# Attention on two-part splits in the two 64-row halves of TensorE, with the value products copied out by ScalarE

**Trace summary.** How to read it: one execution, slowest core, us unless ns; L and a number is a source line. 1 busy time by engine, 2 the same in 40 slices (tenths; PEclk the granted TensorE clock), 3 DMA queues, 4 the chain that set the end, 5 groups by cost and what they waited for, 6 DMA issues and landing times.

```text
span 1112.0 us, 18582 instructions
## 1 busy us (share of the span) xinstructions
PE 1053.8 (95%) x6436; PEld 488.2 (44%) x6436; DVE 846.4 (76%) x1170; ACT 741.9 (67%) x1442; POOL 524.3 (47%) x514
## 2 busy tenths in 40 slices
PE   5998899999999999999999999999999999999996
PEld 4871122222222222222299999995222222222236
DVE  7879998888888888888755555556887888888315
ACT  5860466667777777777766566566777777777870
POOL 1440404903877776768300000003868888877800
PEclk9995799999999999999999999999999999999998
DMA  5637104051432534525056667667594964856306
GB/s 166 178 108 113 58 1 106 2 105 23 84 75 105 151 121 126 155 87 170 9 166 203 205 206 228 195 208 150 76 167 81 168 92 63 123 102 117 50 13 227
DMA packets 137113, 132.92 MB, mean 120 GB/s; under 512 B 32000, under 2 KB 120576, under 8 KB 137024
## 3 DMA queue, kind: packets, MB, share of 16 engines
q1 hardware_dynamic: 110384, 95.36, 33.0%
q0 software_dynamic: 25408, 35.97, 16.7%
q10 hardware_dynamic: 1232, 0.42, 0.1%
HBM read 73.59 MB, written 56.66 MB: 117 GB/s over the span
## 4 chain that ended last, share of the span: by engine, by line
PE 72%; DVE 14%; DMA 5%; ACT 4%; issue 3%; SPq 1%; DVEq 0%; ACTq 0%
PE psum L1160 18%; PE psum L1080 17%; PE psum L1194 17%; PE psum L263 16%; DVE qmax L850 8%; DMA ring<-xg 3%; ACT probs L739 3%; PE psum L1236 2%; PE psum L1256 1%; DMA attn_inv<-inv 1%; DVE stats L806 1%; DVE rest L860 1%; DVE xT_lo L837 1%; DMA XB<-x_in 0%; DMA attn_sum<-O_sb 0%
## 5 line engine op out<-in xcount | busy, mean ns | idle before, releaser
L739 ACT ACTIVATE probs<-psum 128x512 f32<-128x512 f32 x1024 | 551.2, 599 | 191.8 <-PE psum L1194 168.9
L850 DVE TENSOR_REDUCE qmax<-psum 128x1 f32<-128x1024 f32 x512 | 603.7, 1218 | 95.2 <-PE psum L1080 94.2
L1080 PE MATMUL psum<-KS,QS 96*128 96x512 bf16 x1024 | 319.4, 395 | 15.1 <-DVE qmax L850 13.3
L640 POOL DMA_INDIRECT XB<-yg,slots x128 | 198.0, 1547 | 275.2 <-DMA yg<-y_sb 227.5
L1194 PE MATMUL psum<-QS,KS 99*128 99x512 bf16 x1024 | 318.1, 385 | 2.0 <-ACT probs L739 1.2
L1160 PE MATMUL psum<-probs,V 128*32 128x512 f32 x2048 | 274.2, 607 | 4.1 <-ACT probs L739 1.9
L1194 PEld LDWEIGHTS psum<-QS,KS 99*128 99x128 bf16 x1024 | 94.5, 97 | 335.7 <-ACT probs L739 261.7
L1080 PEld LDWEIGHTS psum<-KS,QS 96*128 96x128 bf16 x1024 | 95.4, 99 | 117.8 <-DVE qmax L850 50.7
L626 POOL DMA_INDIRECT xg<-XB,slots x128 | 123.0, 961 | 42.1 <-issue 40.8
L998 DVE TENSOR_TENSOR fx_lo<-psum,fx_hi 128x512 fp32r<-128x512 f32 x72 | 49.7, 691 | 52.9 <-ACT fx_hi L748 52.8
L1160 PEld LDWEIGHTS psum<-probs,V 128*32 128x32 f32 x2048 | 40.6, 108 | 110.8 <-ACT probs L739 104.9
(11 more groups left out here) (204 smaller groups left out, 1075.1 us busy)
## 6 DMA issues: line engine op xcount, KB each, us to landing
ring<-xg SPq DMA_DIRECT2D x72, 260.0 KB, 3.0
yg<-y_sb SPq DMA_DIRECT2D x72, 256.0 KB, 2.1
QS<-q_parts SPq DMA_DIRECT2D x96, 128.0 KB
XB<-x_in SPq DMA_DIRECT2D x16, 512.0 KB, 5.7
attn_num<-O_sb SPq DMA_DIRECT2D x64, 64.0 KB
num_sb<-attn_num SPq DMA_DIRECT2D x8, 512.0 KB, 5.9
out<-XB SPq DMA_DIRECT2D x8, 512.0 KB, 8.1
q_parts<-part SPq DMA_DIRECT2D x8, 384.0 KB, 2.6
```

The lines of the kernel that those rows point to most:

```text
L640: pool.indirect_dma_start(XB[:, t, 0:D], None, yg[:, :], bass.IndirectOffsetOnAxis(slots[:, k, t:t + 1], 0), compute_op=ALU.add).then_inc( ...
L739: act.activation(probs[s % 2][:, r, :], banks[bank_of(u, p, n == NGRP - 1)][:, :], ACT.Exp, scale=SCALE).then_inc(exp_done, 1)
L850: dve.tensor_reduce(qmax[:, v:v + 1], psum[:, at:at + 2 * BANK], AX_X, ALU.max).then_inc(mx_read, 1)
L1080: last = pe.matmul(banks[bank + half], QS[p][0:KROWS, head, P * qt:P * (qt + 1)], KS[p][0:KROWS, BANK * half:BANK * (half + 1)], start=Tru ...
```

**Starting point.**

- median of 3 runs: 1111.95 us (1107.66 to 1112.74)
- profiled execution: 1114.03 us, span 1112.0 us
- TensorE busy in the span: 1053.8 us (95%)
- VectorE busy: 846.4 us (76%)
- ScalarE busy: 741.9 us (67%)
- GpSimd busy: 524.3 us (47%)
- chain that ended last, by engine: PE 72%, DVE 14%, DMA 5%, ACT 4%

**Reference program.**

```
xn  = layernorm(x)                          # x: 4 x 1024 x 256, float32
q   = xn @ Wq   (16 heads of 16)            # k, v: 4 heads of 16, each shared by 4 query heads
out = softmax(q k^T / 4) v                  # per batch and head, 1024 x 1024 scores
attention = out @ Wo
scores  = sigmoid(xn @ router.T); choice = scores + bias
keep the 2 best of 4 expert groups, the 4 best experts in them
w   = 2.5 * scores / sum(scores of the 4)
moe = sum over the 4 experts of w * (silu(xn @ wg.T) * (xn @ wu.T)) @ wd.T
result = x + attention + moe
```

**Patch.** Queries and keys are split into two parts in fp32r (ScalarE writes the first, VectorE the rest; the third part and GpSimd's part of it go). A stack has three part products, 48 rows, and two rows for the maximum. Rows 0 to 63 of the arrays hold query heads 0 and 2 of a group, rows 64 to 127 heads 1 and 3, with a copy of the keys in each half. A maximum's pair is now one product in each half; each is placed on its own beside a score that uses the other half. Maxima run 3 pairs ahead instead of 5, and the splitting chain of the maxima has three VectorE operations instead of four. The copies of the value products out of the bank (two per group) move from VectorE to ScalarE.

```diff
-Q_PARTS = (0, 0, 1, 1, 0, 2)
-K_PARTS = (0, 1, 0, 1, 2, 0)
+Q_PARTS = (0, 0, 1)
+K_PARTS = (0, 1, 0)
+HALF = 64
...
+    AHEAD = 3
+    SPREAD = 1.8
+    TURN_AT = 57
...
+        def max_at(v):
+            if v < AHEAD:
+                return TURN_AT + 2 + 2 * v
+            return 1 + 2 * int((v - AHEAD) * SPREAD / 2 + 0.5)
...
# ScalarE
+            def output(n, qb):
+                act.wait_ge(pv_done, STEPS * n + KT * (qb + 1) + PV0)
+                if n > 0:
+                    act.wait_ge(o_stored, 16 * 2 * REP * n)
+                act.activation(O_sb[:, qb, :], banks[7], ACT.Copy).then_inc(o_done, 1)
...
+                        if u == 5 and n > 0 and n != FFN_AT + 1:
+                            output(n - 1, 1)
+                        if u == REP * KT + 5:
+                            output(n, 0)
...
# VectorE
-                dve.tensor_reduce(qmax[:, v:v + 1], psum[:, at:at + 2 * BANK], AX_X, ALU.max).then_inc(mx_read, 1)
+                keys, pair = v % 2, v // 2
+                dve.tensor_reduce(qmax[:, keys, :, pair], psum[:, at:at + 2 * BANK].rearrange("p (h k) -> p h k", h=2),
+                                  AX_X, ALU.max).then_inc(mx_read, 1)
...
# TensorE
+            def half_product(m, v, bank, half):
+                keys, pair = v % 2, v // 2
+                head, qt = pair // KT, pair % KT
+                rows = slice(HALF * half, HALF * half + KROWS)
+                return pe.matmul(banks[bank + half], QS[m % RING][rows, head, P * qt:P * (qt + 1)],
+                                 KS[m % RING][rows, BANK * keys:BANK * (keys + 1)], start=True, stop=True)
...
+            def first_half(m, v):
+                pe.wait_ge(mx_read, PAIRS * m + v - 1)
+                if v == 1:
+                    pe.wait_ge(mrows_done, m)
+                half_product(m, v, pair_bank(v), 0)
+
+            def second_half(m, v):
+                half_product(m, v, pair_bank(v), 1).then_inc(mx_done, 1)
...
-            def beside(n, s, k):
-                begin, end = slot(s, k)
+            def beside(n, u):
                 if n + 1 < NGRP:
...
+                    for v in range(AHEAD, PAIRS):
+                        if u == max_at(v) + 1:
+                            second_half(n + 1, v)
+                    for v in range(AHEAD, PAIRS):
+                        if u == max_at(v):
+                            first_half(n + 1, v)
+                    if u == TURN_AT:
                         turn_maxima(n + 1)
...
-                        pe.matmul(banks[bank_of(u, p, last_group)], KS[p][0:KROWS + 3, P * kt:P * (kt + 1)],
-                                  QS[p][0:KROWS + 3, r, BANK * qb:BANK * (qb + 1)], start=True, stop=True).then_inc(st_done, 1)
-                        beside(n, s, r)
+                        rows = slice(HALF * (r % 2), HALF * (r % 2) + KROWS + MROWS)
+                        pe.matmul(banks[bank_of(u, p, last_group)], KS[p][rows, P * kt:P * (kt + 1)],
+                                  QS[p][rows, r // 2, BANK * qb:BANK * (qb + 1)], start=True, stop=True).then_inc(st_done, 1)
+                        beside(n, u)
```

More of the change, by code:

```diff
@@ L7 @@
 F32R = mybir.dt.float32r
-BF16 = mybir.dt.bfloat16
 I32 = mybir.dt.int32
@@ L42, in build_layer @@
     KROWS = NPART * HD
+    MROWS = 2
+    HEADS = REP // 2
     NGRP = NB * NG
@@ L69, in build_layer @@
     RW = D + 4
-    XGR = 5
+    XGR = 4
     YR = 4
@@ L78, in build_layer @@
     out_t = out.rearrange("b s d -> (b s) d").rearrange("(t p) d -> p t d", p=P)
-    q_parts = nc.dram_tensor("q_parts", [3, NB * D, SEQ], BF16, kind="Internal").ap()
-    k_parts = nc.dram_tensor("k_parts", [3, NB * KV, SEQ], BF16, kind="Internal").ap()
+    q_parts = nc.dram_tensor("q_parts", [2, NB * D, SEQ], F32, kind="Internal").ap()
+    k_parts = nc.dram_tensor("k_parts", [2, NB * KV, SEQ], F32, kind="Internal").ap()
     attn_num = nc.dram_tensor("attn_num", [NB * D, SEQ], F32, kind="Internal").ap()
@@ L101, in build_layer @@
         ident = sb("ident", [P, P], F32)
-        ident_bf = sb("ident_bf", [P, P], BF16)
         bias_sb = sb("bias_sb", [P, E], F32)
@@ L107, in build_layer @@
         pads = sb("pads", [P, E], U32)
-        zero32 = sb("zero32", [P, PAIRS], F32)
+        zeros = sb("zeros", [P, 2, PAIRS // 2], F32)
         wts = sb("wts", [P, TOPK, NT], F32)
@@ L128, in build_layer @@
         shift = sb("shift", [P, NT], F32, sa)
-        part = [sb(f"part_{j}", [P, 3, BANK], BF16, sa) for j in range(3)]
-        rest = [sb(f"rest_{j}", [P, BANK], F32, sa) for j in range(3)]
+        part = [sb(f"part_{j}", [P, 2, BANK], F32R, sa) for j in range(3)]
         logits = sb("logits", [P, NT, E], F32, sa)
@@ L167, in build_layer @@
         sb("room", [P, 2 * E * WE], F32)
-        KS = [sb(f"KS{p}", [P, SEQ], BF16) for p in range(RING)]
+        KS = [sb(f"KS{p}", [P, SEQ], F32R) for p in range(RING)]
         V = [sb(f"V{p}", [P, KT, 2 * HD], F32) for p in range(RING)]
[L171 to L174, removed]
+        qmax = sb("qmax", [P, 2, 2, PAIRS // 2], F32)
+        negmx = sb("negmx", [P, 2, PAIRS // 2], F32)
+        mtile = sb("mtile", [P, P], F32)
+        mparts = mtile[:, 0:MROWS * PAIRS].rearrange("p (h a q) -> p h a q", h=2, a=MROWS)
+        mrows = sb("mrows", [MROWS * PAIRS, P], F32)
         O_sb = sb("O_sb", [P, QB, BANK], F32)
-        QS = {p: sb(f"QS{p}", [P, REP, SEQ], BF16) for p in range(RING) if p != FFN_AT % RING}
+        QS = {p: sb(f"QS{p}", [P, HEADS, SEQ], F32R) for p in range(RING) if p != FFN_AT % RING}
         bb = ExitStack()
         probs = [sb(f"probs{p}", [P, REP, BANK], F32, bb) for p in range(2)]
-        QS[FFN_AT % RING] = sb(f"QS{FFN_AT % RING}", [P, REP, SEQ], BF16, bb)
+        QS[FFN_AT % RING] = sb(f"QS{FFN_AT % RING}", [P, HEADS, SEQ], F32R, bb)
         bb.close()
-        spare = probs[1][:, :, :].rearrange("p r t -> p (r t)").bitcast(BF16)
         parts = [[part[j][:, :, :] for j in range(3)],
-                 [a.rearrange("p (i t) -> p i t", i=3) for a in
-                  (spare[:, 0:3 * BANK], spare[:, 3 * BANK:6 * BANK],
-                   O_sb[:, :, :].rearrange("p q t -> p (q t)").bitcast(BF16)[:, 0:3 * BANK])]]
+                 [probs[1][:, 0:2, :].bitcast(F32R), probs[1][:, 2:4, :].bitcast(F32R), O_sb[:, :, :].bitcast(F32R)]]
         fx_hi = [sb(f"fx_hi{p}", [P, KC, 2 * P], F32R) for p in range(2)]
@@ L205, in build_layer @@
         qk_done, vr_done, vr_read = sem("qk_done"), sem("vr_done"), sem("vr_read")
-        p1_done, rest_done, p2_done, p3_done = sem("p1_done"), sem("rest_done"), sem("p2_done"), sem("p3_done")
+        p1_done, p2_done = sem("p1_done"), sem("p2_done")
+        ones_done = sem("ones_done")
         parts_stored = [sem("parts_stored0"), sem("parts_stored1")]
@@ L282, in store_parts @@
                     dst, row = (q_parts, D * (n // 2) + P * j) if j < 2 else (k_parts, KV * (n // 2))
-                    for done in (p1_done, p2_done, p3_done):
-                        sp.wait_ge(done, 3 * n + j + 1)
+                    sp.wait_ge(p1_done, 3 * n + j + 1)
+                    sp.wait_ge(p2_done, 3 * n + j + 1)
                     sp.dma_start(dst[:, row:row + M, BANK * (n % 2):BANK * (n % 2 + 1)].rearrange("i p t -> p i t"),
-                                 parts[n % 2][j][0:M, :, :]).then_inc(parts_stored[n % 2], 16)
+                                 parts[n % 2][j][0:M, :, :].bitcast(F32)).then_inc(parts_stored[n % 2], 16)
             def load_stacks(m):
@@ L290, in load_stacks @@
                 for s, (i, j) in enumerate(zip(Q_PARTS, K_PARTS)):
[L291 to L295, removed]
+                    for half in range(2):
+                        at = HALF * half + HD * s
+                        heads = q_parts[i, m * REP * HD:(m + 1) * REP * HD, :].rearrange("(j h d) t -> h d j t", h=2, d=HD)
+                        sp.dma_start(QS[p][at:at + HD, :, :].bitcast(F32), heads[half]).then_inc(stacks_loaded[p], 16)
+                        sp.dma_start(KS[p][at:at + HD, :].bitcast(F32),
+                                     k_parts[j, m * HD:(m + 1) * HD, :]).then_inc(stacks_loaded[p], 16)
             def load_v(m):
@@ L302, in negmax @@
                 sp.wait_ge(mrows_done, m + 1)
-                sp.dma_start(QS[m % RING][KROWS:KROWS + 3, :, :].rearrange("a h (t q) -> a (h t) q", q=P),
-                             mrows[:, :]).then_inc(negmax_loaded, 16)
+                for half in range(2):
+                    at = HALF * half + KROWS
+                    sp.dma_start(QS[m % RING][at:at + MROWS, :, :].rearrange("a j (t q) -> a (j t) q", q=P).bitcast(F32),
+                                 mrows[PAIRS * half:PAIRS * (half + 1), :]).then_inc(negmax_loaded, 16)
             def next_loads(n):
@@ L338, in _ @@
                         sp.wait_ge(parts_stored[q], 16 * 3)
+                    sp.wait_ge(ones_done, 2 * RING)
                     load_stacks(0)
@@ L452, in _ @@
             pool.memset(XB[:, :, D:RW], 0.0).then_inc(zero_set, 1)
```

(87 more changed lines are left out.)

**Predicted.** TensorE bound attention groups at 2.84 us a step; with overlap the other engines would. Groups fall from 45.5 to about 43 us, some 14 of 16 gaining 2 to 3 us: 35 us, giving 1077 us (1045 to 1112, 8 in 10).

**After the run.** Change in run time: +16.7%.

The changed kernel takes 1296.33 us (median of 4 runs, 1289.54 to 1300.57) against 1110.81 us before. The ratio is 1.1668, 95% interval 1.1609 to 1.1726.

A forecast was written before the change was run, and what follows sets the result against it.

The forecast's parts named there:

- the feed-forward stays: Feed-forward stage: its time was forecast to stay as before, adding nothing to the 35 us gain.
- the sum: Attention groups: TensorE's step 2.0 to 2.2 us, VectorE's path 43.5 us, ScalarE 39.5 us; group about 43 us.
- the last group stays: Last attention group: bound by ScalarE, its time was forecast to stay as before.
- The front: Start of the kernel: loses the third part, so a few us at most were to be saved.
- The mechanism of the gain: Attention step: maximum half runs beside the score in the other 64 rows, taking most of 4 x 0.22 us away.
- The rival in the forecast: Attention: no overlap, step stays 2.84 us, ScalarE's copies add 15 to 20 us: 1130 us; slower by over 0.5%: 0.10.
- the forecast's 45.5 for a group before: Attention group before the change: 45.5 us, forecast to fall to about 43 us.
- VectorE's total: VectorE in a group: 32 reductions of 1.22 us, 39 us, plus a chain of some 2 us at the turn.

**Why the prediction was wrong.**

The prediction said 1077 us, faster, by letting scores and maxima run side by side in the two halves of the array, with feed-forward and last group as before. The kernel took 1296.33 us against 1110.81.

**The main cause is one the forecast did not look at: the ring of buffers for the feed-forward's gathered token rows went from 5 places to 4** (`XGR`, a line that the diff as shown leaves out). The step "the feed-forward stays" failed. The kernel before with four places alone went from 1109.79 to 1192.39 us, its feed-forward from 202 to 290 us. The kernel after with a fifth place came down from 1296.33 to 1207.8 us, its feed-forward from 292 to 203 us. So 83 to 89 of the 185.5 us are this one number. The rows pass through a queue in which the next load stands behind the store of a result. With four places TensorE reaches the place before the load has landed: in the kernel before with four places, 54.6 us of its waits are for it, against 3.3 with five. The clock falls behind some of these waits (0.91 in the stage instead of 1.00, which is 2.4 GHz), which lengthens it further.

**The second cause is the clock in attention, which the sum took as given.** From the third group on, the trace before shows it at 1.00 there, but with 99 and 96 rows of the array at work in the score and maximum products. The change left 50 and 48, and with them the step "the last group stays" failed too (33.6 us became 56.4, at a clock of 0.50). That the rows matter was shown in both directions. The old kernel with 51 rows, otherwise the same on TensorE, ran attention at 0.50 and took 1731.31 us. The new kernel with five places, its products widened to 64 rows by loads that add nothing to the result, went from 1207.8 to 1164.47 us, and its last group from a clock of 0.50 to 0.95. Idle time is not needed for it: over 620.00 us of attention the 51-row kernel's TensorE was busy for 619.45 us, at half the clock. But waits have a share: with 64 rows the clock from group 2 to group 7 was 0.98, and shorter waits for VectorE made it 1.00.

These two causes, 88.5 and 43.3 us, make up about 132 of the 185.5 us. The other 54 are mostly a group that is longer even at full clock, the last group, and the drops that stayed. The front, said to lose a few us, was 1.9 us longer (first exponential at 121.5 us instead of 119.6).

**The mechanism of the gain was right, and its size was not.** The halves do overlap: their products start 0.01 us apart. The rival in the forecast, that they would not, did not come true. But a step was said to fall from 2.84 us to 2.0 to 2.2 us on TensorE and came to 2.61. The sum set TensorE, VectorE and ScalarE side by side and took the largest. In fact the step is a loop through two of them: 0.99 us of values, a score of 0.44, an exponential of 0.61 that frees a bank, a score of 0.50, and a few hundredths between them. Sixteen steps are 41.8 us.

**A group at full clock came to 48.2 us, not 43, and so was slower than the 46.3 before** (the forecast's 45.5 for a group before is sixteen undisturbed steps, without the wait at the turn of the maxima). The placing, 1.8 units a pair, rounded to every second unit, puts two pairs beside the same score three times in a group, and TensorE waits there for VectorE with the scores behind it. With VectorE's reductions cut to half their keys a group fell to 45.2 us and the kernel, with five places and 64 rows, from 1164.47 to 1097.79 us. The forecast had VectorE's total right (1.22 us a reduction) but spread its lag evenly. In one group at full clock (286 to 334 us), the starts of the value products account for all that lies above sixteen steps of 2.61 us: these three waits cost 1.74 us each, and twice the values wait for a copy on ScalarE, which lengthens those steps by 0.60 and 0.64 us. One of the two (start us, us, instruction, and in brackets the idle us before it and what ended it):

```profile
314.81 1.07 PE L1157 MATMUL psum<-probs,V 128*32 128x512 f32 x8 [0.57 <-ACT O_sb L725]
```

With the short reductions the three waits still cost 0.59 to 0.83 us each and the copies as much as before, which gives the 45.2. The copies were not tried alone.

**What stays open.** The last group still took 39.0 us with 64 rows and a clock of 0.95, against 33.6 before. With the short reductions it took 37.5 us at a clock of 1.00, so most of this is not the clock. The trace of that run shows a step of 2.18 us (values 1.07, two scores 0.48, an exponential 0.59) where it was 2.07 before, and about a us more at each of the two copies; no run tried either alone. Nor was it separated whether the clock follows the number of rows or the numbers in them: the added rows held values of the second part, not zeros.

**What to carry to other kernels.**

Read the small numbers of a diff too: a buffer that gives up a place to make room belongs in the sum of the stage that uses it, with the time from its release to its landing set against the places left. A packing that shortens a contraction can change the clock, as it did here. Before it is priced at the old pace, run the old kernel with the new number of rows. And where engines wait for each other in order, look for the longest loop through all of them: here it took 2.61 us a step, more than any one engine's sum.

**What the runs showed of the hardware that was not expected.**

The granted clock of TensorE followed how many of the array's rows its score and maximum products used, at unchanged instructions and columns: 1.00 in attention from the third group on with 99 and 96 rows, 0.50 with 51 and 48 while it was busy throughout. Two products of 50 and 48 rows that overlap in two halves kept it at 0.95 in groups 5 to 7 and 0.90 in groups 9 to 14; the same products one after the other lost far more (0.63 in groups 9 to 14, and over groups 5 to 7 0.52):

```profile
418.40:642.30 223.90, 214.54 (x772) 85.17 (x771) 121.69 (x109) 104.33 (x200) 115.52 (x117) 0.52 0.31 80
```

The Trainium skill, page "TensorE: Matmul & The Clock Gate", Part 1, says that a hardware monitor sets this clock by how busy the engine has been. By that rule the 51-row kernel would have run at full speed; the trace does not agree, and the measurement decides: busy time alone did not hold the clock.

The Trainium skill, page "TensorEngine Tiling (Array Packing)", section Theoretical Speedup, gives up to two times for contractions of at most 64 rows; the trace agrees that two such products run at once (starts at 401.61 and 401.62 us), and shows a clock of 0.90 in groups 9 to 14 that takes part of it back.
